# Recommendation tower on one core: eight tables by one-hot in every half, dot products regrouped through DRAM, and the last layers in another order

## The edit

All eight tables with 1,000 rows are looked up by one-hot in every half, and 18 tables are gathered in every half. The 25 transposes and the PSUM copies between `dots` and the features are gone: after a half, SyncE writes `dots` to a DRAM buffer and reads it back with 15 DMAs, whose access patterns put the features on partitions (three chunks of 117), and ScalarE and VectorE split them. `dots` is not overwritten before its store has ended. The raw tables are staged in five buffers instead of three, two of them in the second tile's part of `emb`, so the second tile's first gathers wait for two splits; each table load is two DMAs, of 112 and 13 partitions. TensorE's order in a half is now: eight look-ups, all turns of tile 0, layer 1, dot products of tile 0, all turns of tile 1, layer 2, dot products of tile 1, layer 3. In the last half, layers 1 to 3 of the half before it stand behind its dot products of tile 1. Copies of turned tables alternate between ScalarE and VectorE for both tiles.

```diff
-HOT = [6, 8, 10, 11, 17, 19]
-EXTRA = [25, 21]
+HOT = [6, 8, 10, 11, 17, 19, 21, 25]
-TURNS = "a" * GR + "avavavav"[:GR]
-RAW = 3
+TURNS = ("av" * GR)[:2 * GR]
+RAW = 5
+WIDE = 112
...
+        raw = [emb[:, 1, n * HOT_CH * D:(n + 1) * HOT_CH * D] for n in range(2)]
+        raw += [dots[:, :, :].rearrange("p c g -> p (c g)"), pairs_all, h1]
...
-                sp.dma_start(out, sources[j]).then_inc(s_raw[slot], 16)
+                for part in (slice(0, WIDE), slice(WIDE, parts)) if j < TJ else (slice(0, parts),):
+                    sp.dma_start(out[part], sources[j][part]).then_inc(s_raw[slot], 16)
...
+            def regroup(k):
+                kept = bounce[bass.ds(k, 1), :, :]
+                row, group = COLS * GPH, ROWS * COLS * GPH
+                sp.wait_ge(dots_v, 2 * GB * (k + 1) + 2)
+                sp.wait_ge(dots_a, 2 * GB * (k + 1) + 2)
+                sp.dma_start(kept.rearrange("a p f -> p (a f)"), dots[:, :, :].rearrange("p c g -> p (c g)"))\
+                  .then_inc(dots_kept, 16)
+                sp.wait_ge(pairs_ready, k + 1)
+                sp.wait_ge(dots_kept, 16 * (k + 1))
+                for f, at, r, c, n in feature_blocks():
+                    sp.dma_start(pairs[at:at + n, f, :],
+                                 bass.AP(kept.tensor, kept.offset + r * row + c * GPH, [[row + GPH, n], [group, SPG], [1, GPH]]))\
+                      .then_inc(pairs_in, 16)
+                sp.dma_start(pairs[4 * COLS:FK, 2, :],
+                             bass.AP(kept.tensor, kept.offset + COLS * row + STEPS * GPH, [[GPH, STEPS], [group, SPG], [1, GPH]]))\
+                  .then_inc(pairs_in, 16)
...
+            gather(None, 0)
+            pool.wait_ge(split_lo, 2)
+            gather(None, 1)
...
             def half(k, kind):
-                for n in range(4):
+                for n in range(NH):
                     hot(k, n, first)
-                    if not first:
-                        back(q, n)
...
+                turn(k, 0, kind)
+                if kind == "rest":
                     for m in range(M1):
-                        if m < len(parts):
-                            turn(k, 0, *parts[m], kind)
                         layer1(q, m)
                 gram(k, 0)
+                turn(k, 1, kind)
+                if kind == "rest":
+                    layer2(q, 0, 0, M1)
+                    layer2(q, 1, 0, M1)
                 gram(k, 1)
                 if not first:
+                    if kind == "last":
+                        for m in range(M1):
+                            layer1(q, m)
+                        layer2(q, 0, 0, M1)
+                        layer2(q, 1, 0, M1)
                     layer3(q)
...
+            def pairs_hi_out(q):
+                act.wait_ge(pairs_in, 16 * READS * (q + 1))
+                copy(pairs_hi[0:FK, :, :], pairs).then_inc(pairs_hi_ready, 1)
...
+            def pairs_lo_out(q):
+                dve.wait_ge(pairs_hi_ready, q + 1)
+                rest(pairs_lo[0:FK, :, :], pairs, pairs_hi[0:FK, :, :]).then_inc(pairs_ready, 1)
...
-                dots_out(k, 1, {}, {b: (8 + 2 * b, 2) for b in range(GB)})
+                dots_out(k, 1, kind, {}, {} if kind == "last" else {b: (16 + b, 1) for b in range(GB)})
```

More of the change, by code:

```diff
@@ L32 @@
 ROWS = 32
[L37 to L40, removed]
+STEPS = 13
 FCH = 3
-FK = [128, 128, 64 + REST]
+FK = 4 * COLS + STEPS
+READS = STEPS + 2
 H1, H2 = 512, 256
@@ L47 @@
 HOT_K = HOT_ROWS // HOT_CH
-HOT = [6, 8, 10, 11, 17, 19]
-EXTRA = [25, 21]
-MORE = 4
-GATHERED = [t for t in range(TABLES) if t not in HOT + EXTRA] + EXTRA[::-1]
+HOT = [6, 8, 10, 11, 17, 19, 21, 25]
+GATHERED = [t for t in range(TABLES) if t not in HOT]
 ORDER = GATHERED + HOT
-NG, NH, NE = len(GATHERED), len(HOT), len(EXTRA)
+NG, NH = len(GATHERED), len(HOT)
 TGROUPS = [list(range(a, min(a + 4, NG))) for a in range(0, NG, 4)]
@@ L76, in turned_before, with pair_of, feature_blocks, build @@
     return TURNS[:u].count("v"), TURNS[:u].count("a")
[L79 to L103, removed]
+def pair_of(row, col):
+    return (row, col) if col < COLS else (row + 1, col - COLS)
+def feature_blocks():
+    blocks = []
+    for d in range(1, STEPS):
+        blocks.append(((d - 1) // 4, (d - 1) % 4 * COLS, 0, d, COLS))
+    blocks.append((0, 4 * COLS, 0, STEPS, STEPS))
+    blocks.append((1, 4 * COLS, STEPS, 2 * STEPS, STEPS))
+    return blocks
+def build(nc, ids_tiles, ids_hot, dense_t, tables, w1_dense, w1_pairs, b1, w2, b2, w3, bounce, y):
     fp32, f32r, i32 = mybir.dt.float32, mybir.dt.float32r, mybir.dt.int32
@@ L207, in dots_bank, with loads @@
             return v[:, s * 32:s * 32 + COLS, :]
[L209 to L220, removed]
+        jobs = [(n if n < RAW else n - 3, HOT_K, HOT_CH * D, hot_hi[:, n, :], hot_lo[:, n, :]) for n in range(NH)]
+        jobs.append((4, 128, M1 * H2, w2_hi[:, :], w2_lo[:, :]))
+        jobs.append((3, FK, 2 * H1, w1p_hi[0:FK, 0:2 * H1], w1p_lo[0:FK, 0:2 * H1]))
+        jobs.append((4, FK, H1, w1p_hi[0:FK, 2 * H1:3 * H1], w1p_lo[0:FK, 2 * H1:3 * H1]))
+        jobs.append((3, 128, H1, w1d_hi[:, :], w1d_lo[:, :]))
+        TJ, NJ, FOLD = NH, len(jobs), len(jobs) - 1
+        def loads(j):
+            return 2 if j < TJ else 1
         def staged(eng, j):
             slot, parts, size = jobs[j][:3]
-            eng.wait_ge(s_raw[slot], 16 * sum(job[0] == slot for job in jobs[:j + 1]))
+            eng.wait_ge(s_raw[slot], 16 * sum(loads(i) for i in range(j + 1) if jobs[i][0] == slot))
             if j == FOLD:
@@ L300, in load_next @@
                 load_cast(0, k + 2)
-            with sp.Fori(0, MORE - 1) as k:
-                sp.wait_ge(extra_ready, extras_through("more", k))
-                load_cast_extra(0, k + 1)
+            def regroup(k):
[14 more added lines that the diff above has]
+                  .then_inc(pairs_in, 16)
+            with sp.Fori(0, NHALF - 1) as k:
                 load_next(k)
-            with sp.Fori(MORE - 1, NHALF) as k:
-                load_next(k)
+                regroup(k)
+            regroup(NHALF - 1)
             sp.wait_ge(end_v, END_Y)
@@ L322, in _, with gather @@
                                base=0, pattern=[[-1, 128]], channel_multiplier=1).then_inc(s_ident, 1)
-            def gather(k, t, tables_of_half):
+            def gather(k, t):
                 if k is not None:
@@ L329, in gather @@
                 pool.nop(nofuse=True)
-                for n, table in enumerate(tables_of_half):
+                for n, table in enumerate(GATHERED):
                     pool.indirect_dma_start(
@@ L333, in gather @@
                         bass.IndirectOffsetOnAxis(index[:, t, table:table + 1], 0)).then_inc(gathered[t], 16)
-            for t in range(2):
-                gather(None, t, GATHERED[:NG - NE])
-            with pool.Fori(1, MORE) as k:
+            gather(None, 0)
+            pool.wait_ge(split_lo, 2)
+            gather(None, 1)
+            with pool.Fori(1, NHALF) as k:
                 for t in range(2):
[L339 to L342, removed]
+                    gather(k, t)
         @block.tensor
@@ L381, in turn_drained, with turn @@
                 pe.wait_ge((turned_v, turned_a)[at], count * (k - 1 if u < 0 else k) + done[at])
[L383 to L387, removed]
+            def turn(k, t, kind):
+                pe.wait_ge(gathered[t], 16 * NG * (k + 1))
+                for g in range(GR):
                     u = t * GR + g
@@ L428, in misc_drained @@
                 pe.wait_ge(misc_a, DRAINS.count("a") * q + done[1] + 1)
[L430 to L461, removed]
             def product(out, terms, start=True, stop=True):
@@ L568, in _ @@
             pe.wait_ge(s_consts, 48)
-            with pe.Fori(1, MORE) as k:
-                half(k, "more")
-            with pe.Fori(MORE, NHALF) as k:
+            with pe.Fori(1, NHALF - 1) as k:
                 half(k, "rest")
+            half(NHALF - 1, "last")
             pe.wait_ge(dots_v, 2 * GB * NHALF + 2)
             pe.wait_ge(dots_a, 2 * GB * NHALF + 2)
-            misc_drained(NHALF - 1, 0)
-            for i, ps in enumerate(END_BACK):
-                back_into(ps, i).then_inc(end_full, 1)
             pe.wait_ge(dense_split, NHALF)
@@ L583, in _ @@
                 product(END_LAYER1[m], terms1(m, 0), stop=False)
-            pe.wait_ge(end_v, 2)
-            pe.wait_ge(end_a, 2)
-            for i, ps in enumerate(END_PAIR):
-                pair_into(ps, i).then_inc(end_full, 1)
-            pe.wait_ge(end_hi, 1)
+            pe.wait_ge(pairs_hi_ready, NHALF)
             for m in range(M1):
-                product(END_LAYER1[m], terms1(m, 1)[:2] + terms1(m, 2)[:2], start=False, stop=False)
-            pe.wait_ge(end_lo, 2)
+                product(END_LAYER1[m], [x for f in range(1, FCH + 1) for x in terms1(m, f)[:2]], start=False, stop=False)
+            pe.wait_ge(pairs_ready, NHALF + 1)
             for m in range(M1):
```

(171 more changed lines are left out.)

157 lines of the change are left out of this document (35 added, 122 removed).

## The program it belongs to

```python
e = stack([tbl_t[ids[:, t]] for t in range(26)], axis=1)     # (2048, 26, 128)
sd = einsum('bfd,bd->bf', e, dense)                          # 26 dots with the dense features
ss = einsum('bfd,bgd->bfg', e, e)
pairs = ss[:, iu, ju]                                        # 325 pairs, f < g
h = concatenate([dense, sd, pairs, dense], axis=1)           # 607 features
h = maximum(h @ W_top1 + b_top1, 0)                          # 512
h = maximum(h @ W_top2 + b_top2, 0)                          # 256
y = h @ W_top3                                               # 1
```

## Where the time went without the edit

| what | value |
|---|---|
| time, median of 3 (lowest to highest) | 444.49 us (443.98 to 445.48) |
| span of the profiled execution | 443.2 us |
| TensorE matmul busy | 382.4 us, 86% |
| GpSimd busy | 297.6 us, 67% |
| VectorE busy | 267.3 us, 60% |
| ScalarE busy | 191.7 us, 43% |
| DMA | 35.99 MB, mean 81 GB/s |
| chain that ended last | TensorE 53%, GpSimd 14%, DMA 12%, VectorE 11%, issue 8% |

### Profiler output for the unedited kernel

One profiled execution on the slowest core, in us unless ns is written; L12 is line 12 of the kernel. 1 busy time (PEld: TensorE's weight loads), 2 busy tenths in 40 slices (PEclk: granted clock), 3 DMA queues, 4 the chain that ended last, 5 costly groups with the idle time before them and its releaser, 6 DMA issues.

```text
span 443.2 us, 9157 instructions
## 1 busy us (share of the span) xinstructions
PE 382.4 (86%) x3022; PEld 369.4 (83%) x3022; DVE 267.3 (60%) x847; ACT 191.7 (43%) x607; POOL 297.6 (67%) x317
## 2 busy tenths in 40 slices
PE   0556187999999999999999869997999979996987
PEld 0545086899989999999899768997999968996987
DVE  3664368981789187917791628715693448715653
ACT  1122265336543564356435514364334624364423
POOL 5777437777777767777777777777777777775000
PEclk9988589999999999999999969998899989999889
DMA  6456453232223312321233122422223221421010
GB/s 136 165 181 180 133 143 103 61 92 88 67 53 89 99 43 65 96 80 49 65 92 90 51 63 53 116 62 53 65 85 89 53 65 53 120 56 43 12 37 1
DMA packets 17929, 35.99 MB, mean 81 GB/s; under 512 B 6343, under 2 KB 8903, under 8 KB 17912
## 3 DMA queue, kind: packets, MB, share of 16 engines
q0 software_dynamic: 9920, 20.34, 17.5%
q1 hardware_dynamic: 7992, 15.44, 11.6%
HBM read 35.75 MB, written 0.01 MB: 81 GB/s over the span
## 4 chain that ended last, share of the span: by engine, by line
PE 53%; POOL 14%; DMA 12%; DVE 11%; issue 8%; ACT 1%; SPq 0%; POOLq 0%; DVEq 0%
PE hot_ps L361 18%; POOL emb L331 14%; DMA pairs_all<-tbl 10%; PE misc_ps L466 10%; PE dots_ps L411 9%; PE turn_ps L392 7%; DVE dots L790 5%; DVE onehot L815 4%; PE misc_ps L439 2%; DMA emb<-tbl,index 2%; PE misc_ps L519 1%; PE hot_ps L466 1%; PE misc_ps L452 1%; PE misc_ps L460 1%; PE misc_ps L458 1%
## 5 line engine op out<-in xcount | busy, mean ns | idle before, releaser
L331 POOL DMA_INDIRECT emb<-tbl,index x310 | 296.9, 958 | 108.3 <-issue 94.1
L815 DVE TENSOR_SCALAR onehot<-ids_cast,row_id 125x256 fp32r<-125x256 int32 x408 | 130.2, 376 | 9.2 <-DMA ids_cast<-ids_hot 4.5
L411 PE MATMUL dots_ps<-embT 128*128 128x104 f32 x1024 | 129.6, 279 | 6.0 <-ACT embT L648 1.1
L411 PEld LDWEIGHTS dots_ps<-embT 128*128 128x128 f32 x1024 | 120.1, 191 | 14.9 <-DVE dots L790 10.2
L361 PE MATMUL hot_ps<-onehot,hot_hi 125*128 125x256 f32 x384 | 103.5, 305 | 25.2 <-DVE hot_lo L794 22.1
L361 PEld LDWEIGHTS hot_ps<-onehot,hot_hi 125*128 125x128 f32 x384 | 77.6, 202 | 26.4 <-issue 18.0
L361 PE MATMUL hot_ps<-onehot,hot_lo 125*128 125x256 f32 x384 | 99.3, 293 | 0.0
L648 ACT ACTIVATE dots<-dots_ps 32x104 f32<-32x104 f32 x256 | 63.6, 249 | 55.8 <-PE dots_ps L411 52.9
L790 DVE COPY dots<-dots_ps 32x104 f32<-32x104 f32 x256 | 65.5, 256 | 34.5 <-PE dots_ps L411 30.4
L361 PEld LDWEIGHTS hot_ps<-onehot,hot_lo 125*128 125x128 f32 x384 | 78.0, 203 | 0.0
L392 PE MATMUL turn_ps<-ident,emb 128*128 128x128 f32 x310 | 47.5, 297 | 25.6 <-DMA emb<-tbl,index 14.6
(11 more groups left out here) (118 smaller groups left out, 405.2 us busy)
## 6 DMA issues: line engine op xcount, KB each, us to landing
ids_cast<-ids_hot SPq DMA_DIRECT2D x18, 384.0 KB
emb<-tbl,index POOLq DMA_INDIRECT x310
dots<-tbl SPq DMA_DIRECT2D x3, 500.0 KB
pairs_all<-tbl SPq DMA_DIRECT2D x3, 500.0 KB
dense<-dense_t SPq DMA_DIRECT2D x9, 128.0 KB, 2.3
h<-tbl SPq DMA_DIRECT2D x2, 500.0 KB
ids_cast_extra<-ids_extra SPq DMA_DIRECT2D x5, 128.0 KB, 14.2
h<-w SPq DMA_DIRECT2D x1, 512.0 KB
```

The source lines that it names most:

```text
L331: pool.indirect_dma_start(emb[:, t, n * D:(n + 1) * D], None, tables[table], bass.IndirectOffsetOnAxis(index[:, t, table:table + 1], 0)).t ...
L411: mm = nc.tensor.matmul(out[:, :, 0:COLS], group.rearrange("d s r -> d (s r)"), group[:, :, 0:COLS], start=True, stop=True)
L815: out = nc.vector.tensor_scalar(onehot[0:HOT_K, n % UNITS, c, :], ids, row_id[0:HOT_K, c:c + 1], None, ALU.is_equal)
```

## A guess before measuring

The prediction took VectorE to limit the start and TensorE, no longer GpSimd, the loop: 71 (start) + 291 (six loop turns) + 39 (last half) + 30 (end) = 431 us, 80% range 416 to 450.

## Timing with the edit

The kernel now needs 4.0% more time.

| what | before | after |
|---|---|---|
| time, median (lowest to highest) | 444.24 us (439.45 to 445.48, 4 runs) | 460.87 us (459.99 to 461.64, 4 runs) |
| ratio, 95% interval | | 1.0398 (1.0358 to 1.0439) |
| span of the profiled execution | 443.2 us | 459.8 us |

The account below looks back on a forecast made before the run.

Parts of the forecast that it names:

- What binds the loop before: Kernel before: TensorE's own order in halves 1 to 3, 46.1 us each; then GpSimd's 40 gathers, 50.2 us a half.
- The new loop turn of 48.5 us: Loop: TensorE's 46.1 us with terms -2.8, +1.9, +1, +1.3, -1.5 and +2.5 makes 48.5 us, six times: 291 us.
- the wait: Loop: the features' split waits on ScalarE behind the turns' copies, then on VectorE, while TensorE waits, +2.5 us.
- Turns in one block: Loop, TensorE: turns no longer interleaved with layer 1, +1.3 us.
- the last dot products: Loop: fewer one-hots between the last dots copies, so that they run at tile 0's 7.7 us, -1.5 us.
- 27 transposes less: Loop, TensorE: 27 transposes less at 0.1 us, -2.8 us.
- one look-up more: Loop, TensorE: one more look-up, +1.9 us.
- a lag of the one-hots: Loop, TensorE: one-hots that lag, +1 us.
- The start: Half 0: tables come sooner, VectorE's one-hots, splits and copies are left; it ends at 71 us, 14 earlier.
- Half 7 and the end: Last half without layers 1, 2 and the wait, 39 us; end with layers 1 to 3 of two halves, about 30.
- The way to the other side: Loop and end: the DRAM round trip outlasts the 19 us of look-ups and turns covering it; slower overall had 0.19.
- the 459 us worked out for a late round trip: Round trip of 23 us: wait 4 us longer in six halves and at the end, about 431 + 28 = 459 us.

## Afterwards

### Why the prediction was wrong

431 us with a range to 450 were predicted and 460.87 measured: the wrong side, and outside the range. (The batch runs as 8 halves of 256 samples, each of two tiles; halves 1 to 6 are the loop. A turn is a transpose of gathered rows; layer 1 is the layer behind the pair features, which are split in a high and a low part first.)

1. **What binds the loop before.** The prediction took TensorE's own order for the limit in halves 1 to 3 (46.1 us each) and GpSimd's 40 gathers in halves 4 to 7 (50.2 us each). That holds: in halves 1 to 3 of the kernel before the trace shows no wait of TensorE, and in halves 4 to 6 it waited 11.1 us for gathered rows. With 36 gathers it was GpSimd that waited, 41.6 us over the loop for the next indices.
2. **The new loop turn of 48.5 us: the step that failed.** It was 52.5 us, six times, 315 us instead of 291. The main cause of the slower kernel is a wait of TensorE for the split of the features, and the low granted clock that followed it. With layer 1 on other data, so that it did not wait for the split, the kernel took 436.56 us instead of 460.87; with the split merely put ahead of the turned tables' copies it took 444.21 us. The prediction did have the wait, with 2.5 us, and it was 2.3 to 2.4. It had no term for the clock: it took layer 1 behind the wait at full speed. But TensorE had been busy for only 2.4 of 5.6 us, the granted clock fell to 0.78 and 0.66 in two consecutive halves, and layer 1 took 7.5 to 8.7 us instead of 5.7. That is 2.2 us a half in the mean and 13 us in six halves, the largest part of the 28.8 us between the 431 us predicted and the 459.8 us of the profiled execution; wait and clock together cost 4.5 us a half, about twice the wait's length.
3. **Turns in one block** were taken with 1.3 us, and only those of tile 0, which had been interleaved with layer 1, were named. Before, the turns of tile 0 with layer 1 took 7.8 us and those of tile 1 with layer 2 took 5.2; after, without wait and clock, it is 3.2 + 5.7 = 8.9 and 6.5 us: 1.1 and 1.3 us more, 2.4 in all. The program lets each group of transposes wait for the copy of the group two before it, and in one block nothing else fills that time. Interleaving them again, with the split put first, brought the loop turn from 49.1 to 47.5 us and the time from 444.21 to 434.7 us.
4. **The look-ups and the last dot products.** 27 transposes less (25 of them among the look-ups), one look-up more and a lag of the one-hots were to add 0.1 us, and the look-ups' stage grew by 0.6; the last dot products were to give 1.5 us and gave 1.2. The lag itself was seen rightly: with seven tables by one-hot the stage fell by 2.5 us, VectorE's price of a look-up (five one-hot sets of 2.5 us take 12.5 of the stage's 16.8 us).
5. **The start** was to end at 71 us, an estimate without a sum, and ended at 77.9. The tables did come sooner: ScalarE began to split the last one at 33.0 us instead of 53.5. Then TensorE stood still for 4.5 us, because ScalarE had two splits of weights, whose loads were only issued at 39.8 and 40.3 us, ahead of its copies of turned tables; and the dot products of the two tiles ran at a granted clock of 0.54 and 0.70, in 12.0 and 10.4 us against 7.6 in half 2. VectorE, which the estimate took for the limit, was busy for 54 of 78 us. The order of ScalarE's queue and the clock were not in the estimate. This is read from the trace; no run changed the order of the start.
6. **Half 7 and the end** were predicted with 39 and 30 us and took 39.3 and 27.5.
7. **The way to the other side** that the prediction named, a round trip through DRAM (852 thousand bytes out, the 832 KB of the profile, and 15 reads) longer than the 19 us that cover it, is not what happened. From the store's issue at 183.22 to the last read's issue it is 13 us, and with the round trip cut to 13 KB the kernel takes 462.11 us, the same. The time came out on that side through the clock, the turns and the start; that 460.87 lies close to the 459 us worked out for a late round trip is chance.

ScalarE in the start of the kernel after, where the third line is the copy of turned tables whose bank TensorE waited for:

```profile
43.83 1.06 ACT L535 ACTIVATE w_hi<-h 128x1024 fp32r<-128x1024 f32 x1 [1.10 <-DMA h<-w]
45.70 1.06 ACT L535 ACTIVATE w1p_hi<-pairs_all 117x1024 fp32r<-117x1024 f32 x1 [0.81 <-DMA pairs_all<-w_pairs]
46.66 0.70 ACT L535 ACTIVATE embT<-turn_ps 128x512 f32<-128x512 f32 x1
```

What stays open: how much of the start's gain is the five buffers' and how much the loads' cut in two was not tried apart. The start also differs by several us between executions of the same code for half 0 (it ended at 75.3, 77.9, 78.1, 79.8 and 80.4 us in the five kernels above that look up eight tables).

### What to carry to other kernels

Work that moves off the busiest engine is a gain only if its successor on that engine can start at once: look for where the last producer stands in the other engines' queues, and put the step that releases the busiest engine ahead of copies that have slack. Price a wait of TensorE with what follows it: here 2.3 us of waiting cost 4.5 us, since the next matmuls ran at a lower granted clock. Transposes that must wait for the copy of an earlier result are worth interleaving with other matmuls, which fill that time: here taking them apart cost 2.4 us a half, and interleaving them again with the split first gave 1.5 us back.

### What the runs showed of the hardware

- The same wait did not always cost the same. In two consecutive halves of the kernel after, with 2.3 to 2.4 us of waiting ahead of layer 1, layer 1 got a granted clock of 0.78 and 0.66 and took 7.4 and 8.55 us. With the split first and the turns interleaved, 1.7 us of waiting in half 2 left the clock of the next 7.1 us at 1.00, and the same 1.7 us in half 4 was followed by 8.7 us at 0.80. With the split first alone, TensorE was busy for 2.34 of 3.90 us ahead of layer 1 in half 3 and the clock stayed at 1.00.
- A DRAM round trip of 832 KB out and 15 reads back in pieces of 256 bytes, beside the gathers, ran at no cost in time in the kernel after (460.87 us, and 462.11 with 13 KB each way): the store took 6.0 us to land (median), and issuing the 15 reads took 7.4 us of SyncE's queue. Where the split was put first, ScalarE waited for the reads once, 2.2 us in half 1.
- The load of one raw table (500 KB) in one DMA of 125 partitions let ScalarE start at 11.8 us; in two DMAs of 112 and 13 partitions it started at 7.5 us, both issued at 1.7 us. The Trainium skill, page "DMA: Bandwidth & Descriptors", section "Why a DMA increments its semaphore by 16 and not by 1", states that a DMA is spread over the largest number of engines up to 16 that divides the slowest dimension of both of its sides; worked out from that rule, an estimate, it is 5 for 125 partitions and 16 for 112. The two traces fit that, but they differ in more than this cut, and no run here shows it alone.
